# First attention: all sixteen softmax sums taken by ScalarE's accumulating exp

## What was changed

Every exp of the first attention writes its sum through `accum_out`. VectorE's reduce is left out there, its reciprocal waits for the last exp alone and counts the semaphore up by two. The other attentions keep their reduce.

```diff
-            SUMMED = BANKS[1][1]
...
-                        h0 = SUMMED if L.fside else 0
                         eng.wait_ge(s["exp_done"], T0 + T + 1)
-                        eng.tensor_reduce(sm[:, i, h0:H], pr[i][:, h0 * S2:HK].rearrange("p (h k) -> p h k", k=S2), AX, ALU.add).then_inc(s["sum_steps"], 1)
-                        eng.wait_ge(s["sum_steps"], 2 * (T0 + T) + 1)
+                        if not L.fside:
+                            eng.tensor_reduce(sm[:, i, :], pr[i][:, 0:HK].rearrange("p (h k) -> p h k", k=S2), AX, ALU.add).then_inc(s["sum_steps"], 1)
+                            eng.wait_ge(s["sum_steps"], 2 * (T0 + T) + 1)
                         if has_before(T, 2):
                             eng.wait_ge(s["probs_done"], T0 + T - 1)
-                        eng.reciprocal(rs[:, i, :], sm[:, i, :]).then_inc(s["sum_steps"], 1)
+                        eng.reciprocal(rs[:, i, :], sm[:, i, :]).then_inc(s["sum_steps"], 2 if L.fside else 1)
...
-                            if k < SUMMED:
-                                ins = eng.activation(pr[i][:, at], sc[i][:, at], ACT.Exp, bias=mx[:, i, k:k + 1], scale=-1.0, accum_out=sm[:, i, k:k + 1])
-                            else:
-                                ins = eng.activation(pr[i][:, at], sc[i][:, at], ACT.Exp, bias=mx[:, i, k:k + 1], scale=-1.0)
+                            ins = eng.activation(pr[i][:, at], sc[i][:, at], ACT.Exp, bias=mx[:, i, k:k + 1], scale=-1.0, accum_out=sm[:, i, k:k + 1])
```

## The program it belongs to

```python
att = jnp.einsum('bhqd,bhkd->bhqk', q, k) / jnp.sqrt(jnp.float32(D_K))
att = att * attention_weights            # (2, 16, 1024, 77), the "factors"
att = jnp.where(attention_mask, -jnp.inf, att)
att = jax.nn.softmax(att, axis=-1)       # 16 sums of 77 exps for every token
out = jnp.einsum('bhqk,bhkd->bhqd', att, v)
```

## Baseline

| what | value |
|---|---|
| time, median of 3 runs | 1678.68 us (1678.39 to 1682.38) |
| profiled execution, its own time | 1678.17 us |
| span of the profiled execution | 1676.0 us |
| TensorE busy | 1443.2 us (86%) |
| VectorE busy | 1085.9 us (65%) |
| ScalarE busy | 839.2 us (50%) |
| GpSimd busy | 378.1 us (23%) |
| 120 to 160 us, within the first attention: TensorE, VectorE, ScalarE busy | 36.20, 33.78, 26.41 us |
| starts of two reciprocals that follow each other (L710) | 159.90 and 170.16 us |

### Its profile

How to read it: one execution, slowest core, us unless ns; L and a number is a source line. 1 busy time by engine, 2 the same in 40 slices (tenths; PEclk the granted TensorE clock), 3 DMA queues, 4 the chain that set the end, 5 groups by cost and what they waited for, 6 DMA issues and landing times.

```text
span 1676.0 us, 24009 instructions
## 1 busy us (share of the span) xinstructions
PE 1443.2 (86%) x7932; PEld 1100.3 (66%) x7932; DVE 1085.9 (65%) x2380; ACT 839.2 (50%) x1572; POOL 378.1 (23%) x288
## 2 busy tenths in 40 slices
PE   6799969999998799787888998998997986899565
PEld 5677857888877699665336555555665864889433
DVE  4688866665666577623665757657545566788776
ACT  1466643222212556323977986876882103344274
POOL 1344344223220455410010000000000000555302
PEclk9899979999999899988999999999998998899877
DMA  7433120000000200130000000000000010000001
GB/s 247 152 76 76 30 101 1 1 1 0 0 0 1 74 1 0 59 123 1 1 1 0 1 1 1 1 0 1 1 1 1 1 54 1 1 0 0 1 0 50
DMA packets 33382, 44.48 MB, mean 27 GB/s; under 512 B 11779, under 2 KB 29317, under 8 KB 30742
## 3 DMA queue, kind: packets, MB, share of 16 engines
q1 hardware_dynamic: 33302, 43.44, 7.8%
HBM read 41.34 MB, written 2.10 MB: 26 GB/s over the span
## 4 chain that ended last, share of the span: by engine, by line
PE 45%; issue 22%; DVE 20%; ACT 8%; POOL 5%; DVEq 1%; DMA 0%; POOLq 0%; ACTq 0%; SPq 0%
PE psum L276 8%; PE psum L278 7%; PE psum L277 7%; PE psum L1740 4%; PE psum L1789 4%; POOL f_h_lo L1299 3%; PE psum L1719 3%; PE psum L641 2%; DVE a_sm L706 2%; PE psum L494 2%; PE psum L486 1%; DVE a_sc L750 1%; ACT a_ring L1830 1%; PE psum L659 1%; ACT a_pr L898 1%
## 5 line engine op out<-in xcount | busy, mean ns | idle before, releaser
L1837 ACT ACTIVATE a_ring<-a_fT,a_txt 128x512 f32<-128x512 f32 x306 | 194.2, 711 | 2.8 <-PE psum L1740 2.8
L2020 DVE TENSOR_SCALAR a_ring<-a_fT,a_txt 128x512 f32<-128x512 f32 x310 | 128.7, 482 | 86.6 <-PE psum L1740 86.3
L1830 ACT ACTIVATE a_ring<-a_ring 128x2048 f32<-128x2048 f32 (+1 forms) x80 | 146.8, 1853 | 33.2 <-DVE a_ring L2020 32.8
L1740 PE MATMUL psum<-a_ring,a_wide 128*32 128x512 f32 x1232 | 153.6, 602 | 8.1 <-ACT a_ring L1830 5.7
L921 POOL TENSOR_TENSOR a_pr<-a_pr,a_rs 128x1232 f32<-128x1232 f32 x48 | 108.1, 2252 | 206.4 <-DVE a_rs L710 206.4
L1886 POOL TENSOR_TENSOR rstd<-ve,mhalf 128x4 f32<-128x4 f32 x12 | 13.0, 1086 | 551.8 <-DVE ve L1975 551.8
L276 PE MATMUL psum<-a_A,a_lnT 128*128 (+2 forms) x288 | 115.0, 399 | 22.8 <-DVE a_lnT_lo L761 21.4
L839 ACT ACTIVATE a_pT<-psum 128x512 fp32r<-128x512 f32 (+1 forms) x144 | 65.3, 487 | 112.4 <-PE psum L641 111.9
L1789 PE MATMUL psum<-f_wd,m_h 128*128 128x256 f32 x512 | 121.1, 379 | 0.3 <-DVE x L2100 0.2
L1789 PEld LDWEIGHTS psum<-f_wd,m_h 128*128 128x128 f32 x512 | 96.8, 189 | 16.4 <-issue 0.6
L277 PE MATMUL psum<-a_A_lo,a_lnT 128*128 (+2 forms) x288 | 103.8, 360 | 0.0
(11 more groups left out here) (325 smaller groups left out, 3764.7 us busy)
## 6 DMA issues: line engine op xcount, KB each, us to landing
a_fs<-in_fside SPq DMA_DIRECT2D x8, 1232.0 KB, 6.5
a_mk<-in_mask SPq DMA_DIRECT2D x4, 616.0 KB, 8.9
a_wk<-in_a_Wk SPq DMA_DIRECT2D x2, 1024.0 KB, 5.0
a_wv<-in_a_Wv SPq DMA_DIRECT2D x2, 1024.0 KB, 7.2
a_wqT<-in_a_WqT SPq DMA_DIRECT2D x2, 1024.0 KB, 9.4
a_wo<-in_a_Wo SPq DMA_DIRECT2D x2, 1024.0 KB, 10.9
x<-in_x SPq DMA_DIRECT2D x2, 1024.0 KB, 13.4
f_wg<-in_f_wg SPq DMA_DIRECT2D x1, 2048.0 KB, 8.4
```

What stands on the lines that cost most here:

```text
L1740: ins = eng.matmul(bank(RHO)[32 * q:32 * q + 32], wide[:, e, 31 - r:63 - r], ring[i % RING][:, q, :], start=k == 0, stop=r == last and e = ...
L1830: eng.activation(to[:, 0:len(ts), :], to[:, 0:len(ts), :], ACT.Tanh).then_inc(tanh_done, 1)
L1837: ins = eng.activation(to[:, q, :], fT[c % 2][:, e, :], ACT.Tanh, bias=txt[:, e, col:col + 1])
L2020: ins = eng.tensor_scalar(ring[i % RING][:, q, :], fT[c % 2][:, e, :], txt[:, e, col:col + 1], None, ALU.add)
```

## Timing with the edit

About level: a run takes 0.22% less time than it did.

The changed kernel takes 1675.08 us (median of 20 runs) against 1678.53 us before (20 runs). The ratio is 0.9978, with a 95% interval of 0.9971 to 0.9986: 3.7 us faster ((1 - 0.9978) x 1678.53), between 2.3 and 4.9 us. (The two medians alone differ by 3.5 us. One run of the 20 took 1912.9 us at a lower TensorE clock (0.73 granted, 0.94 in the others) and is left out of the ratio.

What follows compares the result with a forecast made beforehand. A VectorE-ScalarE loop was taken to bound each first-attention tile: 1.08 us removed, exps ending 0.54 us later, so the reciprocal 0.5 us sooner, 8 us over 16 tiles. Forecast 1670.7 us, between 1667.8 and 1675.5.

Steps and rivals of the forecast that it cites:

- the loop: First attention: a loop through VectorE and ScalarE sets the pace of one tile of tokens, 10.26 us.
- both terms of the sum: Per tile of the first attention: 1.08 us taken off the path, against exps ending 0.54 us later on ScalarE.
- What bounds the stage: First attention: VectorE waits about 0.88 us per tile for the last exp, then sums, reciprocal and the next tile's scores follow.
- ScalarE's part begins with the minimum of the first bank and holds sixteen exps: First attention, ScalarE: VectorE's row minimum of the first bank lets the sixteen exps begin; tile pace 10.26 us.
- The reads cost 0.54 us: ScalarE, first attention: ten more accumulator reads, in steps of 0.342 us, end the exps 0.54 us later.
- The saving is 1.08 us: VectorE, first attention: the sum stands on the path in full, 1.08 us from its start to the reciprocal's.
- All sixteen tiles gain alike: First attention: the reciprocal starts 0.5 us sooner per tile, over 16 tiles 8 us.
- TensorE can follow 0.5 us: TensorE waits for VectorE's low part of the input about 0.86 us per tile, so it can follow 0.5 us.
- ScalarE's later copies might hold up TensorE: Copies of transposed probabilities, 0.54 us later, delay TensorE's products; 0.3 us lost per tile gives 1683.5 us; slower 0.03.

## Looking back

### Why the prediction was half right

The direction and the loop were forecast rightly and the kernel did become faster, inside the stated range, but by 3.7 us instead of 8 us; where ScalarE's part of the loop begins, and both terms of the sum, were wrong. **The main cause of the measured time:** the reduce that is left out shortens the pace-setting loop by 0.93 us per tile, and the ten accumulator reads that replace it lengthen the same loop by 0.69 us. With the reads put in and the reduce kept, the kernel took 1692.86 us (12.9 us slower than before); with the reduce left out and no reads, 1664.80 us (15.1 us faster). 0.93 - 0.69 = 0.24 us per tile.

Behind the 0.24 us stands one wait. In a tile where ScalarE ran its exps without a pause (the third), ten plain ones took 2.60 us and ten accumulating ones 3.52 us: ten reads cost 0.92 us, about as much as the reduce had cost (0.93 us). In the steady tiles of the kernel before, the same ten plain exps took 2.85 us, since ScalarE waited 0.22 us for VectorE's minimum of bank 2 (the fourth last exp began 0.47 us after the one ahead of it instead of 0.25 us, and 0.035 us after that minimum was done). The reads filled this wait, and what they filled is about all that the change gained. This is read from the traces; no run moved bank 2's minimum.

- **What bounds the stage** (VectorE waits for the last exp, sums, takes the reciprocal, and goes on to the next tile): right. Without the reduce the tile came down from 10.21 to 9.25 us.
- **That ScalarE's part begins with the minimum of the first bank and holds sixteen exps**: wrong. In the steady tiles of the changed kernel it begins with bank 1's minimum and holds the ten exps of banks 1 and 2. With the six exps of bank 0 made plain the kernel took 1675.61 us and its tile 9.95 us, as the changed kernel's 1675.08 us and 9.94 us; ScalarE just waited 0.58 us for the minimum of bank 1. In the kernel before, where the exps were plain, it began still later, with bank 2's minimum, and held four exps (1.14 us from that minimum to the end of the last exp; 1.84 us after the change: again 0.7 us).
- **The reads cost 0.54 us**: this is the term that was too small; 0.69 us was measured. The forecast counted ten steps of 0.342 us on from the end of the sixth read, as if one chain of sixteen ran through. But bank 1's exps begin anew, behind VectorE's minimum. In a running chain an exp starts 0.09 to 0.10 us after the start of the read ahead of it, inside that read; the first exp of bank 1 started 0.22 us after it (166.21 - 165.99, and 153.63 - 153.41 after the change). So ten accumulating exps take 3.53 us from their own start (nine starts 0.345 us apart and 0.44 us to the end of the last read), and the ten plain ones, their wait included, 2.85 us.
- **The saving is 1.08 us**: also off; 0.93 us was measured. 1.08 us is the reduce's start to the reciprocal's in one tile of a pair; in the other it is 0.99 us (159.90 - 158.91). And the step that waits for ScalarE starts 0.08 to 0.10 us after ScalarE's end when it is the reciprocal in the changed kernel (0.18 to 0.21 us in the other tile), where the reduce started 0.02 to 0.04 us after it. Why these gaps differ no run shows.
- **Two errors of 0.15 us on one side**, in a difference of two terms of which each is several times the difference, made 0.52 us out of 0.24 us (the sum had 0.02 us for the signal besides).
- **All sixteen tiles gain alike**: wrong. From the first tile's exps of bank 1 to the last reciprocal the trace is 2.95 us shorter, and 2.59 us of it come from ten tiles in the middle. The third tile gained nothing: its exps ran as one chain, where the reads cost the full 0.92 us. In the last three tiles ScalarE waited for bank 2's minimum 0.06 us or not at all, and they gained 0.02 to 0.09 us each. That 16 x 0.24 = 3.8 us lies so near the measured 3.7 us is in part luck; the measured interval, 2.3 to 4.9 us, holds both.
- **TensorE can follow 0.5 us**: right, with more room than that; it followed 0.96 us when the reduce alone was gone, and was then busy 119.32 of 120 us.
- **ScalarE's later copies might hold up TensorE**: they did not in the steady part. The first copy's share of the pair that starts at 157.07 ends at about 157.6 (half of 1.06 us), and TensorE begins its products at 157.94. From 70 to 216 us TensorE waited for these copies twice, 0.2 us before 206.38 and 3.0 us before 215.91, both at the stage's end, where the kernel before had such a wait of 2.6 us too.

The Trainium skill, Perfetto Trace Analysis, section "Optimizing Scalar/DVE Operations", says that the profiled latency of an instruction is about twice its data-access overhead, since the half that acknowledges the write overlaps the next instruction. The traces agree that instructions overlap, though what overlaps no run shows: a plain exp is recorded with 0.345 us and the next begins 0.25 us after it ((1.61 - 0.345) / 5). An accumulating exp is recorded with the same 0.345 us and the next exp begins only after 0.345 us: the cost stands in the distance between starts, not in the duration of the exp.

The Trainium skill, VectorE: DVE Perf Modes, section "Rules for kernel authors", calls `tensor_reduce` the slowest operation of VectorE and advises restructuring where it is on the hot path. These traces don't show it as slower than its neighbours: over 128x462 f32 the minimum takes 0.63 us and the product with the factors 0.64 us. Leaving out the reduce of 128x770 (0.95 us) did gain 0.93 us per tile, but the restructured form cost 0.69 us.

### What to carry to other kernels

When work moves from one engine of a loop to another engine of the same loop, price both from the instruction that really begins the path on each engine (the first exp behind the last row minimum that ScalarE waited for) up to the next engine's start, and do it in two neighbouring tiles. That instruction can change with the change: here it was the first exp of bank 2 before and the first exp of bank 1 after. A timeline row that joins many instructions can hide a wait inside it, so divide it, and compare the distance between starts with a run of the same instructions that nothing interrupts. The price of an accumulator output is that distance with the output less the distance without, times the number of such instructions behind the last wait, less the wait that they fill; those ahead of that wait were free here. If saving and price are nearly equal, the forecast is their difference and has the errors of both, and for half of such a change no gain may be left to measure, as with twelve accumulating exps (ratio 1.0002, 0.9991 to 1.0014).

### What the runs showed of the hardware that was not expected

- The accumulator read is recorded with 0.19 us but lengthens a run of 77-column exps by about 0.09 us each (0.345 against 0.25 us between starts), the last one included (0.44 us from its exp's start to the read's end, against 0.345 us).
- The third tile shows it without any wait. Its sixteen exps ran as one chain, behind a copy for which ScalarE had waited for TensorE. The kernel before, then the changed one:

```profile
82.42 0.35 ACT L866 ACTIVATE a_pr<-a_sc,a_mx 128x77 f32<-128x77 f32 x1
...
84.48 2.60 ACT L868 ACTIVATE a_pr<-a_sc,a_mx 128x77 f32<-128x77 f32 x10
```

```profile
81.51 0.36 ACT L864 ACTIVATE a_pr<-a_sc,a_mx 128x77 f32<-128x77 f32 x1
...
83.57 0.35 ACT L864 ACTIVATE a_pr<-a_sc,a_mx 128x77 f32<-128x77 f32 x1
...
86.90 0.19 ACT L864 ACTIVATION_READ_ACCUMULATOR a_pr<-a_sc,a_mx 128x1 f32 x1
```

The last ten take 2.60 us plain and 3.52 us accumulating (86.90 + 0.19 - 83.57). From the first of the sixteen to the reciprocal it is 5.79 us in both kernels (88.21 - 82.42, 87.30 - 81.51): with the wait for bank 2's minimum gone, reads and reduce cost the same. The tile took 10.31 us in the changed kernel and 10.03 us before. TensorE was busy all 10.00 us from 80 to 90 us in both.
